# Serialised carry operations in the fill of the scatter stage, and ScalarE as the one that copies turned spans out of PSUM

**Profiler page.** The page is one execution under the profiler, slowest core; times in us unless marked ns, Lnnn a source line. Parts: engine busy times, 40 slices in busy tenths (PEclk is TensorE's granted clock), DMA queues, the critical chain, the costliest instruction groups (busy, mean ns, idle before and its releaser), DMA issues. The chain is left out here.

```text
span 6095.9 us, 39957 instructions
## 1 busy us (share of the span) xinstructions
PE 2196.8 (36%) x7915; PEld 1450.8 (24%) x7915; DVE 4459.5 (73%) x8652; ACT 1568.9 (26%) x2963; POOL 4504.4 (74%) x4335
## 2 busy tenths in 40 slices
PE   0000000000522331001666677633357767775221
PEld 0000000000411110000444465433333434443110
DVE  9999996899389779996999688777756766674110
ACT  0000000222411121011333233255545545553000
POOL 7777777777677748877777677577767767775777
PEclk9999999999855565555888788755579989886555
DMA  1111111111277622124444334365645545553110
GB/s 45 28 30 36 27 28 31 25 24 24 79 114 123 107 53 63 48 82 120 110 110 106 55 65 65 57 103 102 101 72 90 86 79 78 88 87 78 47 48 20
DMA packets 639291, 416.98 MB, mean 68 GB/s; under 512 B 357169, under 2 KB 590548, under 8 KB 638791
## 3 DMA queue, kind: packets, MB, share of 16 engines
q0 software_dynamic: 138336, 87.62, 17.4%
q1 hardware_dynamic: 481148, 299.06, 16.8%
q10 hardware_dynamic: 19562, 27.75, 1.4%
HBM read 229.31 MB, written 187.47 MB: 68 GB/s over the span
## 5 line engine op out<-in xcount | busy, mean ns | idle before, releaser
L1015 POOL DMA_INDIRECT gin_ring<-tab,QB x784 | 791.1, 1009 | 242.0 <-issue 238.5
L1015 POOL DMA_INDIRECT c_ring<-tab,QB x784 | 771.8, 984 | 242.7 <-issue 238.4
L1981 PE MATMUL c_psU<-spline,c_hzT 97*128 97x288 f32 x1568 | 553.2, 501 | 230.8 <-DVE c_V L1936 223.6
L1666 POOL DMA_INDIRECT nodes<-H,a_out x392 | 474.0, 1209 | 175.7 <-issue 119.1
L1015 POOL DMA_INDIRECT sort_ring<-in_x_dram,sort_raw x392 | 434.4, 1108 | 119.7 <-issue 119.2
L1015 POOL DMA_INDIRECT sort_ring<-xe_tab,b_place x392 | 422.2, 1077 | 122.7 <-issue 119.2
L1015 POOL DMA_INDIRECT l_ring<-agg_tab,QA x392 | 407.7, 1040 | 119.3 <-issue 119.3
L2897 POOL DMA_INDIRECT out_dram<-out_rowr,b_out x392 | 387.0, 987 | 141.9 <-issue 119.1
L1015 POOL DMA_INDIRECT c_ring<-a_tab,b_place x392 | 392.2, 1001 | 121.3 <-issue 105.4
L1015 POOL DMA_INDIRECT l_ring<-in_x_dram,a_own x376 | 391.7, 1042 | 118.7 <-issue 114.3
L1981 PEld LDWEIGHTS c_psU<-spline,c_hzT 97*128 97x128 f32 x1568 | 341.4, 232 | 361.0 <-issue 197.5
(11 more groups left out here) (636 smaller groups left out, 7649.5 us busy)
## 6 DMA issues: line engine op xcount, KB each, us to landing
a_tab<-l_rows SPq DMA_DIRECT2D x49, 468.0 KB, 3.1
tab<-c_rows SPq DMA_DIRECT2D x147, 128.0 KB, 2.0
x_lin<-c_ring SPq DMA_DIRECT2D x49, 256.0 KB, 3.1
c_din<-dst_lin SPq DMA_DIRECT2D x98, 128.0 KB, 3.3
c_ring<-tab SPq DMA_DIRECT2D x98, 128.0 KB, 3.1
c_ring<-tab,QB POOLq DMA_INDIRECT x784, 3.3
dst_lin<-c_yd SPq DMA_DIRECT2D x98, 128.0 KB, 2.8
c_xin<-x_lin SPq DMA_DIRECT2D x98, 128.0 KB, 4.0
```

The costliest lines, as they stand in the source:

```text
L1015: pool.indirect_dma_start(out=ring[:, at + j, :], out_offset=None, in_=table, in_offset=bass.IndirectOffsetOnAxis(ap=idx[:, w:w + 1], axis ...
L1666: pool.indirect_dma_start(out=g.nodes2, out_offset=bass.IndirectOffsetOnAxis(ap=A.out[:, w:w + 1], axis=0), in_=Z[:, w, :], in_offset=None ...
L1981: ins = pe.matmul(self.psU[i % 2][:, t, 0:288], self.hzT[c % 2][:, (2 * i + t) * P:(2 * i + t + 1) * P], w[:, :, :].rearrange("p o j -> p ...
```

**Starting point.**

| | us |
|---|---|
| median of 3 runs (lowest, highest) | 6111.73 (6103.9, 6125.8) |
| the profiled execution, its own time | 6097.7 |
| its span | 6095.9 |
| GpSimd busy in the span | 4504.4 (74%) |
| VectorE busy | 4459.5 (73%) |
| TensorE matmul busy | 2196.8 (36%) |
| ScalarE busy | 1568.9 (26%) |
| the 392 stores of the scatter stage, busy | 474.0, mean 1209 ns |
| idle time of GpSimd before them | 175.7, of it 119.1 its own issue |

**Reference program.**

```python
h = relu(batch_norm(ef @ W1 + b1, gamma1, beta1))
h = relu(batch_norm(h @ W2 + b2, gamma2, beta2))
out = segment_sum(h, row, num_segments=n)      # row is sorted here
x = x + out
h = maximum(layernorm(x), 0)                   # what the next layer reads
```

**Change tried.** The copy of a turned span from PSUM into the scan tile moves from VectorE to ScalarE. ScalarE's rectification runs one span ahead of it. The column with the running sum is copied by VectorE one span earlier, right after the scans. In `fill`, the two series of 32 multiply-adds get a wait after each operation in place of one wait at the end of the series; the scans stay as they are.

```diff
@@ scalar engine
+            def rectify(j):
+                a, e = spans[j]
+                act.activation(ZT[:, a:e], ZT[:, a:e], ACT.Relu, bias=b2.shift[:, :], scale=b2.scale[:, :]).then_inc(relu, 1)
+
+            rectify(0)
             for j, (a, e) in enumerate(spans):
-                act.activation(ZT[:, a:e], ZT[:, a:e], ACT.Relu, bias=b2.shift[:, :], scale=b2.scale[:, :]).then_inc(relu, 1)
+                if j + 1 < pairs:
+                    rectify(j + 1)
                 if j >= 2:
                     act.wait_ge(summed, 2 * (j - 1))
                 act.copy(joins(j)[:, :, 0], g.zerow[:, 0:D // 2]).then_inc(masked, 1)
                 act.copy(joins(j)[:, :, 1:width(j) + 1], over(A.same[:, span(j)], 1, D // 2)).then_inc(masked, 1)
+                act.wait_ge(turned, j + 1)
+                if j >= 2:
+                    act.wait_ge(made, j - 1)
+                act.copy(sums(j)[:, :, 1:width(j) + 1].rearrange("p f w -> p w f"), psE[j % 2][:, 0:e - a].rearrange("p (t f) -> p t f", f=D)).then_inc(moved, 1)
@@ vector engine, a span
                 if j == 0:
                     link.inc(v.memset(T[:, :, 0], 0.0))
-                else:
-                    link.inc(v.tensor_copy(T[:, :, 0], sums(j - 1)[:, :, width(j - 1)]))
-                v.wait_ge(turned, j + 1)
-                v.tensor_copy(sum_, psE[j % 2][:, 0:e - a].rearrange("p (t f) -> p t f", f=D)).then_inc(moved, 1)
                 v.wait_ge(moved, j + 1)
@@
                 v.wait_ge(summed, 2 * (j + 1))
+                if j + 1 < pairs:
+                    link.inc(v.tensor_copy(sums(j + 1)[:, :, 0], T[:, :, n]))
                 link(v.tensor_tensor(z_, z_, sum_, ALU.add))
@@ vector engine, fill
                 for f in range(D):
-                    link.inc(v.scalar_tensor_tensor(whole[:, :, f], first[:, :], c.carry[:, f:f + 1], whole[:, :, f], ALU.mult, ALU.add))
-                v.wait_ge(lk, link.n)
+                    link(v.scalar_tensor_tensor(whole[:, :, f], first[:, :], c.carry[:, f:f + 1], whole[:, :, f], ALU.mult, ALU.add))
@@
                 for f in range(D):
-                    link.inc(v.scalar_tensor_tensor(whole[:, :, f], sfx[:, :], cf.carry[:, f:f + 1], whole[:, :, f], ALU.mult, ALU.add))
-                v.wait_ge(lk, link.n)
+                    link(v.scalar_tensor_tensor(whole[:, :, f], sfx[:, :], cf.carry[:, f:f + 1], whole[:, :, f], ALU.mult, ALU.add))
```

**Predicted.** GpSimd's indirect stores were taken to hold the changed stage. About 31 us from the fill and 3 us from the span loop made 34 us off 6111.7, so 6078 us, 8 times in 10 between 6061 and 6096 us.

**Effect.** The kernel now needs 0.56% less time.

| | us |
|---|---|
| changed kernel, median of 4 runs (lowest, highest) | 6073.08 (6072.07, 6079.66) |
| kernel before, same chip, median of 4 runs | 6110.12 (6103.9, 6125.8) |
| ratio, with its 95% interval | 0.9944 (0.9929 to 0.9959) |
| the profiled execution of the changed kernel | 6079.66, span 6077.5 |

37 us, or 0.6%, are gone by the medians; the interval allows 25 to 43 us, for the runs of before spread over 22 us. The two profiled executions, 6097.7 and 6079.66 us, differ by only 18 us. The profiled execution of the changed kernel was the slowest of its four, and its trace shows a likely part of the reason. First the page's header and group line: the stores took 453.4 us in place of 474.0, with the same 175.7 us of idle time before them (56.6 before the first store, the rest GpSimd's own issue), so GpSimd is still never made to wait between stores.

The account below looks back on a forecast made before the run.

Parts of the forecast that it names:

- The main cause: Scatter stage: GpSimd's 392 stores hold it; dense multiply-adds in the fill shut out two, for 25.59 and 23.00 us.
- The sum: Scatter stage: 31 us from the fill's two multiply-add series plus 3 us from the span loop, 34 us off 6111.7.
- span loop: Span loop: moving the PSUM copies to ScalarE disturbs the stores less, perhaps 3 us gained.
- the pace of the scans: Fill, multiply-adds with waits: 1.74 us a store instead of 1.28, about 17 stores, 8 us excess in a series.
- VectorE's own path: Scatter stage: two series grow about 3 us each, the copies save about 24; VectorE ends near 2803 us, before GpSimd.
- that the move pays little: Span loop copies to ScalarE: VectorE ends ahead of GpSimd at 2815 us, so the move gains perhaps 3 us.
- that dense multiply-adds shut the stores out, and dense scans do not: Fill: single stores take 25.59 and 23.00 us beside unseparated multiply-adds, but 1.44 us beside equally dense scans.
- The other side: Fill: pauses between dependent multiply-adds too short, both stores stay shut out, series 3 us longer, about 6116 us; no separate chance.

**Why the forecast held, and where its steps were off.**

**The main cause.** The scatter stage was held by GpSimd's 392 indirect stores, and two of these were shut out for 25.59 and 23.00 us while VectorE ran 32 multiply-adds with no wait between them. With a wait after each, in all eight such series that were profiled, no store takes over 1.73 us. With the copies moved to ScalarE and these waits left out, stores of 25.51 and 26.45 us were back, and the time was 0.9993 of the kernel before (0.9983 to 1.0002); with the waits and without the move it was 0.9976. Forecast were 34 us off and 6078 us; measured were 37 us off and 6073.08 us, and in a second comparison on another chip 26 us off (6067.56 against 6093.52 us).

**The sum.** The stage's stores are best counted by what they take beyond the undisturbed pace of 1.28 us (0.98, and 0.30 of issue; 1.286 unrounded). The changed kernel was profiled twice. In the first profile a store of 16.21 us was caught in the scans, the 32 operations between the two series that have no waits in either kernel, and the stage was only 20.6 us shorter than before. Here is the second, on the other chip, in which no store was caught, against that of before:

| beyond 1.286 us a store, us | before | after | difference |
|---|---|---|---|
| span loop | 20.1 | 12.6 | -7.5 |
| between the loop and the fill | 1.5 | 1.9 | +0.4 |
| fill, both series and the scans | 56.2 | 30.3 | -25.9 |
| the rest of the stage | 11.5 | 12.4 | +0.9 |

This makes 32 us, of 593.5 - 561.2 = 32.3. The forecast had 31 us for the fill: it took the pace of the scans, 1.74 us a store or 8 us in a series, for the multiply-adds with waits. Measured is 2.00 us a store, 11.5 us in a series, since a store beside them takes 1.70 us and not 1.44. The span loop was put at 3 us and gave 7.5. The two errors of size nearly cancelled, and that is luck; so is part of how near 34 came to 37, since the stage shows 32 us at most and the second comparison 26.

**VectorE's own path.** Forecast were 3 us more for each series and VectorE's end near 2803 us; measured are 4.3 us more (32.0 against 27.7) and ends of 2806.2 and 2802.7 us in the two profiles. This was right as far as it went.

**A step that failed: that the move pays little.** With the waits alone, and the copies left on VectorE, the last store started at 2820.1 us instead of 2846.3, yet the next stage began only 12 us earlier. VectorE's last operation ended at 2828.0 us and is followed by transfers on the sync queue, so that the next stage's first transfer came at 2836.9 us, and GpSimd stood idle for 16.23 us. The forecast compared the ends of VectorE and GpSimd and left those 9 us out. It also priced the move only for what it gives the stores, not for what it keeps from becoming the limit, though its own numbers had VectorE at 2820.6 + 6 = 2826.6 us without the move, behind GpSimd's 2815. The move alone gave a ratio of 0.9993, which can't be told from none; the waits alone gave 0.9976 (0.9966 to 0.9986); both together gave 0.9944 and 0.9956 in two comparisons.

**Another step that failed: that dense multiply-adds shut the stores out, and dense scans do not.** The first profile of the changed kernel has a store of 16.21 us in the scans, which nobody touched; in the second there is none. And the trace of before already had stores that passed dense multiply-adds, in the second series, ahead of the one of 23.00 us:

```profile
2462.57 27.69 DVE L1778 SCALAR_TENSOR_TENSOR ZT<-l_sfx,l_fcarry,ZT 128x392 f32<-128x392 f32 x32
2462.76 1.64 POOL L1666 DMA_INDIRECT nodes<-H,a_out  x1 [0.30 <-issue]
2464.70 1.42 POOL L1666 DMA_INDIRECT nodes<-H,a_out  x1 [0.30 <-issue]
2466.43 1.39 POOL L1666 DMA_INDIRECT nodes<-H,a_out  x1 [0.30 <-issue]
2468.12 23.00 POOL L1666 DMA_INDIRECT nodes<-H,a_out  x1 [0.31 <-issue]
```

So a dense series lets stores through until one is caught, and the long ones stayed caught to the end of their series. The ends fit: the stores of 25.59 and 16.21 us ended 0.86 and 0.83 us after the last operation of their series (2404.96 + 25.59 = 2430.55 against 2429.69; 2426.04 + 16.21 = 2442.25 against 2441.42). With a wait after every fourth multiply-add, 28 of 31 stores took 1.41 to 1.58 us, and the two that were caught, for 2.31 and 3.33 us, ended 0.86 and 0.85 us after an operation at which VectorE waited. A pause frees a caught store, then, but isn't always needed: one of 2.30 us, just ahead of the one of 16.21, got through the scans without any. At 28.8 us a series in place of 32.0, the ratio with every fourth wait, 0.9946 (0.9927 to 0.9965), can't be told from that of a wait after each.

**The other side.** The strongest doubt was that the pause between two dependent multiply-adds is too short for a store, put at 6116 us (its own terms, two series 3 us longer and 3 us from the move, make 6115). It did not come true: operations of 0.965 us that start 1.00 us apart let every store through.

**Why a store is held** was not shown. Both multiply-adds and scans read two inputs from SBUF, and stores are slower beside either: 0.98 us alone, 1.43 us beside dense scans, 1.70 us beside multiply-adds with waits. The page "SBUF — State Buffer" of the Trainium skill, section "Who interferes with whom", has VectorE and GpSimd share one pair of SBUF ports. It says that a VectorE instruction with two SBUF inputs contends with a GpSimd instruction that reads SBUF, not with one that only writes it, and it infers that preparing a GpSimd transfer needs the write side, so that VectorE's `tensor_tensor` leaves it alone. The trace agrees that the two engines disturb each other; the inference, carried over to multiply-adds and scans, differs from it. The same page's section "A bandwidth-pool intuition that's wrong (but worth ruling out)" has a transfer beside a VectorE copy blocked until about 115 ns after VectorE's end. The 16.21 and 25.59 us beside operations of about 1 us each differ from a hold of one instruction, and the measurement decides. That the caught store waits for a moment in which the ports are free, which overlapping operations (941 and 1034 ns long on average in the two dense series of before, which start 0.86 us apart) seldom leave, is an inference: no run here looks at the ports.

**What stays open.** How a store comes to be caught, in all four fully dense series of multiply-adds that were profiled and in one of six profiled series of dense scans, was not settled. Nor was it isolated which operation of the span loop disturbs the stores less after the move; a part of the 7.5 us, about 3 by estimate, is only that 13 fewer stores fall into the shorter loop, at 0.24 us beyond the undisturbed pace each (20.1 over 83).

**What to carry to other kernels.**

When one engine issues indirect transfers back to back and another runs dense vector work beside it, look for the longest single issue and not for the mean: one of 25 us in 392 is nearly invisible in a mean of 1.2 us. Here a short wait after every fourth operation cost VectorE 1 us in a series of 28, and the longest store was 3.33 us. Before counting on such a gain, follow every other engine to the end of the stage, its last transfers included, since that path sets how much of the gain can be kept, and a change off the critical path may be what makes room for it.

**What the runs showed of the hardware that was not expected.**

- An indirect store of 0.98 us can be held for 16 to 26 us beside VectorE operations of about 1 us; the five that were ended 0.83 to 0.86 us after the last operation of their series; the same program did it in the scans in one profiled execution (16.21 us) and not in another.
- Pauses of 0.03 us were enough: with a wait after each, the multiply-adds follow one another every 1.00 us at 0.965 us each, and no store takes over 1.73 us.
- ScalarE's copies of 128x512 f32 out of PSUM into strided columns took 1018 ns on average, VectorE's 991 ns (25 each, of which one is half as wide).
